# FP4 rounding by an add and a subtract instead of seven comparisons

**Profile.** How to read it: one execution, slowest core, us unless ns; L and a number is a source line. 1 busy time by engine, 2 the same in 40 slices (tenths; PEclk the granted TensorE clock), 3 DMA queues, 4 the chain that set the end, 5 groups by cost and what they waited for, 6 DMA issues and landing times. The chain is left out here.

```text
span 7887.6 us, 99107 instructions
## 1 busy us (share of the span) xinstructions
PE 5650.7 (72%) x32450; PEld 2632.6 (33%) x32450; DVE 4777.4 (61%) x7398; ACT 2235.1 (28%) x2726; POOL 1140.6 (14%) x820
## 2 busy tenths in 40 slices
PE   5558888888888888233368887612788854877777
PEld 2224444444444444122233333411333321222222
DVE  4546556666666666788846666641566654666666
ACT  0012212122121122011134443100344421555555
POOL 0012222222222222000000000035000000000000
PEclk7769889899898998666679998755899975787877
DMA  1034444444444444100022222212222222111121
GB/s 34 28 62 65 61 62 66 66 67 61 60 67 65 67 64 60 24 16 20 15 86 81 85 83 81 75 37 47 83 83 84 80 77 69 48 60 59 49 64 53
DMA packets 496727, 475.87 MB, mean 60 GB/s; under 512 B 70684, under 2 KB 432196, under 8 KB 486532
## 3 DMA queue, kind: packets, MB, share of 16 engines
q1 hardware_dynamic: 489240, 467.56, 28.8%
q0 software_dynamic: 7296, 5.45, 0.5%
HBM read 168.11 MB, written 146.03 MB: 40 GB/s over the span
## 5 line engine op out<-in xcount | busy, mean ns | idle before, releaser
L598 DVE TENSOR_REDUCE a_mx<-a_ps 128x2 f32<-128x1024 f32 (+2 forms) x1320 | 1446.7, 1112 | 685.5 <-PE a_ps L358 467.7
L522 ACT ACTIVATE a_PT<-a_ps 128x1024 f32<-128x1024 f32 x1152 | 1156.5, 1023 | 928.5 <-PE a_ps L370 621.5
L843 PE MATMUL a_ps<-a_qs,a_ks 65*128 65x512 f32 (+3 forms) x2048 | 813.5, 518 | 313.0 <-DMA a_qs<-a_nm 313.0
L960 ACT ACTIVATE a_PT<-a_ps 128x1024 f32<-128x1024 f32 x320 | 326.5, 1020 | 1605.4 <-PE a_ps L845 1605.4
L456 PE MATMUL a_ps<-a_PT,a_V 128*32 128x512 f32 (+3 forms) x6144 | 697.2, 543 | 13.9 <-ACT a_PT L522 12.3
L353 PE MATMUL a_ps<-a_ks,a_qs 48*128 48x512 bf16 (+7 forms) x3168 | 529.7, 359 | 156.5 <-DVE a_mx L598 98.1
L365 PE MATMUL a_ps<-a_qs,a_ks 51*128 51x512 bf16 (+7 forms) x3072 | 500.5, 370 | 172.3 <-DVE a_mx L598 159.2
L1017 DVE TENSOR_REDUCE a_mx<-a_ps 128x2 f32<-128x768 f32 (+3 forms) x390 | 398.8, 1043 | 309.1 <-PE a_ps L836 308.9
L843 PEld LDWEIGHTS a_ps<-a_qs,a_ks 65*128 65x128 f32 x2048 | 369.3, 218 | 636.5 <-DMA a_qs<-a_nm 345.4
L1072 DVE RECIPROCAL a_rec<-a_ps 128x512 f32<-128x512 f32 x128 | 429.7, 3357 | 131.9 <-PE a_ps L858 129.7
L548 POOL CAST a_part<-a_rest 128x512 bf16<-128x512 f32 x108 | 66.0, 611 | 2841.5 <-DVE a_rest L577 1617.5
(11 more groups left out here) (253 smaller groups left out, 8972.9 us busy)
## 6 DMA issues: line engine op xcount, KB each, us to landing
stack<-a_part SPq DMA_DIRECT2D x648, 128.0 KB, 1.8
a_qs<-stack SPq DMA_DIRECT2D x102, 384.0 KB
a_ks<-stack SPq DMA_DIRECT2D x102, 384.0 KB
a_qs<-a_rot SPq DMA_DIRECT2D x132, 256.0 KB, 4.9
a_ks<-a_rot SPq DMA_DIRECT2D x132, 256.0 KB, 5.7
a_khh<-a_hi SPq DMA_DIRECT2D x264, 128.0 KB, 7.7
a_qs<-a_nm SPq DMA_DIRECT2D x1170, 2.0 KB
a_XT<-xnT SPq DMA_DIRECT2D x71, 256.0 KB, 10.4
```

The costliest lines, as they stand in the source:

```text
L522: nc.scalar.activation(PT[:, g % 2, e, :], ps[:, at:at + U], ACT.Exp, scale=scale).then_inc(exp_done, 1)
L598: nc.vector.tensor_reduce(out, src, AX.X, ALU.max).then_inc(mx_done, 1)
L843: pe.matmul(ps[:, a:a + S - kt * P], ks[0:K2, h, kt * P:(kt + 1) * P], qs[0:K2, h, kt * P:S], start=(a % 512 == 0), stop=False, skip_group ...
L960: nc.scalar.activation(PT[:, int(s[1:]), :], ps[:, at:at + U], ACT.Exp, scale=scale).then_inc(act_read, 1)
```

**Starting point.**

| what | before |
|---|---|
| time, median of 3 runs | 7890.85 us (7888.56 to 7904.31) |
| the profiled execution's own time | 7889.35 us |
| its span | 7887.6 us |
| VectorE busy over the span | 4777.4 us (61%) |
| TensorE busy over the span | 5650.7 us (72%) |
| quantise of the first h / of the last h: start of the product that makes v | 3252.8 / 3926.6 us |
| granted TensorE clock, 3240 to 3420 us | 0.63 |
| the same, 4100 to 4400 us (the attention stage that follows) | 0.91 |
| VectorE / TensorE busy in 3240 to 3420 us (180 us) | 149.79 / 62.27 us |

**Task.**

```python
_GRID = [0.0, 0.5, 1.0, 1.5, 2.0, 3.0, 4.0, 6.0]
_MID = [0.25, 0.75, 1.25, 1.75, 2.5, 3.5, 5.0]

def fp4_quant_dequant(x):
    xb = x.reshape(shape[:-1] + (shape[-1] // 16, 16))
    scale = max(abs(xb), axis=-1, keepdims=True) / 6.0
    scale = maximum(scale, 1e-12)
    xn = xb / scale
    idx = searchsorted(_MID, abs(xn))
    return (_GRID[idx] * sign(xn) * scale).reshape(shape)

def fp4_linear(x, w):
    return einsum('bsk,nk->bsn', fp4_quant_dequant(x), fp4_quant_dequant(w))

gate = fp4_linear(x, w_gate)           # w_gate, w_up: 352 x 128
y = fp4_linear(x, w_up)
out = fp4_linear(silu(gate) * y, w_down)   # w_down: 128 x 352
```

**Change tried.**

`quantise` scales v as before, but with a reciprocal that is first multiplied by 1 - 2^-23. It then takes the exponent bits of v, raises that power of two to at least 1, multiplies it by 1.5 x 2^22, adds the result to v and subtracts it again, so that v is rounded to the step of its binade; a last product gives it its scale. The comparisons, the second and third temporary (c) and the separate handling of the sign are gone. The counts NX and NCH only follow the number of chained instructions.

```diff
-        v, a, c = sb("v", [P, QB, BK]), sb("a", [P, QB, BK]), sb("c", [P, 2, QB, BK])
+        v, a = sb("v", [P, QB, BK]), sb("a", [P, QB, BK])
...
-        NX, NCH = 15, T + 15 + 1
+        NX, NCH = 9, T + 9 + 1
...
             link(nc.vector.reciprocal(rsc[0:r, 0:n], scl[0:r, 0:n]))
+            link(nc.vector.tensor_scalar(rsc[0:r, 0:n], rsc[0:r, 0:n], 1.0 - 2.0 ** -23, None, ALU.mult))
             link(nc.vector.tensor_tensor(V, s3, bc(rsc), ALU.mult))
-            link(nc.vector.tensor_scalar(bits(A), bits(V), 0x7FFFFFFF, None, ALU.bitwise_and))
-            gt = lambda out, m, into: nc.vector.scalar_tensor_tensor(out=out, in0=A, scalar=m, in1=into,
-                                                                     op0=ALU.is_gt, op1=ALU.add)
-            link(nc.vector.tensor_scalar(C0, A, 5.0, 2.0, ALU.is_gt, ALU.mult))
-            link(gt(C0, 3.5, C0))
-            link(gt(C0, 2.5, C0))
-            link(nc.vector.tensor_scalar(C1, A, 1.75, None, ALU.is_gt))
-            link(gt(C1, 1.25, C1))
-            link(gt(C1, 0.75, C1))
-            link(gt(C1, 0.25, C1))
-            link(nc.vector.scalar_tensor_tensor(out=C1, in0=C0, scalar=2.0, in1=C1, op0=ALU.mult, op1=ALU.add))
-            link(nc.vector.scalar_tensor_tensor(out=C1, in0=C1, scalar=0.5, in1=bc(scl), op0=ALU.mult, op1=ALU.mult))
-            link(nc.vector.tensor_scalar(bits(V), bits(V), -0x80000000, None, ALU.bitwise_and))
-            return nc.vector.tensor_tensor(bits(d3), bits(C1), bits(V), ALU.bitwise_or)
+
+            link(nc.vector.tensor_scalar(bits(A), bits(V), 0x7F800000, None, ALU.bitwise_and))
+            link(nc.vector.tensor_scalar(A, A, 1.0, 1.5 * 2.0 ** 22, ALU.max, ALU.mult))
+            link(nc.vector.tensor_tensor(V, V, A, ALU.add))
+            link(nc.vector.tensor_tensor(V, V, A, ALU.subtract))
+            return nc.vector.tensor_tensor(d3, V, bc(scl), ALU.mult)
```

More of the change, by code:

```diff
@@ L1365, in quantise @@
             bc = lambda t: t[0:r, 0:n].unsqueeze(2).broadcast_to([r, n, BK])
-            V, A, C0, C1 = v[0:r, 0:n, :], a[0:r, 0:n, :], c[0:r, 0, 0:n, :], c[0:r, 1, 0:n, :]
+            V, A = v[0:r, 0:n, :], a[0:r, 0:n, :]
             bits = lambda t: t.bitcast(I32)
```

**Estimate beforehand.** The prediction took VectorE's quantisation chain to bound the kernel in this stage. Savings of 158 us on h, 56 on x and 15 on the weights sum to 229 us, giving 7662 us, with a range of 7644 to 7680 us.

**Outcome.** The edit saved 3.2% of the run time.

The changed kernel takes 7637.85 us (median of four runs, 7629.43 to 7641.48) against 7889.7 us (7888.33 to 7904.31) beside it: a ratio of 0.9675, with a 95% interval of 0.9658 to 0.9692. That is 252 us less, 23 us more than the sum had.

The account below looks back on a forecast made before the run.

Parts of the forecast that it names:

- the sum: Whole kernel: 158 us from h, 56 from x and 15 from the weights make 229 us less, so 7662 us.
- VectorE's chain of quantisation: Quantisation stage: each instruction waits for the one before, so what leaves the chain leaves the time, until another engine is last.
- that of h: Quantisation of h: five tensor-tensor and two scalar operations go, 9.9 us each time, 158 us over sixteen.
- an add or a subtract of two tensors would cost what a comparison with accumulation costs: Quantisation on VectorE: a tensor-tensor operation lasts as long as a scalar-tensor-tensor one, 1.63 and 1.627 us on h.
- The weights: Weight quantisation: six small tiles at 1.9 us each and about 3 us for the wide one, 15 us together.
- the last wait: Transposes of x: ScalarE's read of their bank ends last, so 3.5 of 4.3 us count; fifteen batches give 52 us.
- the term put at nothing: TensorE in this stage: denser work may lift its clock a little above 0.63 and give some more; no size given.
- the strongest way to end slower: Next attention stage: TensorE granted only 0.63 instead of 0.91, costing about 300 us, so 7960 us; slower had chance 0.01.
- the first x: First batch's quantisation of x: 4 us less, beside the 52 us of the other fifteen batches.

**Why the direction was right and the size too small.**

The main cause of the gain is the one forecast: the stage is bound by VectorE's chain of quantisation, and the chain lost five tensor-tensor operations and two scalar ones per quantisation. The cleanest figure is that of h: from its reduction to its transposes a batch took 21.30 us before and 11.38 us after, 9.92 us less, and 16 batches make 159 us of the 252 us measured. The forecast had 9.9 us and 158 us. With h and the weights changed and x left as it was, the kernel took 0.9787 of the time of before, which is about 168 us less.

That an add or a subtract of two tensors would cost what a comparison with accumulation costs was right: 1.62 to 1.63 us on h for both. An operation with one tensor input took 0.89 us over the same 1408 elements. The Trainium skill, "VectorE: DVE Perf Modes", section "The perf-mode tier table (the rule you actually need)", lets float32 `tensor_scalar` run at twice the rate of `tensor_tensor`. The trace agrees: 427 and 895 ns at 512 and 1408 elements are 0.52 ns an element, 693 and 1627 ns are 1.04, and both pairs leave 0.16 us that does not grow with the size. The change therefore gains by count and not by kind; most of what it removed was of the slow kind.

The weights were right: seven tiles gave 15 us, as forecast.

On x, the forecast said that ScalarE's copy of the transposed, normalised batch would become the last wait, and that only 3.5 of VectorE's 4.3 us would count. The wait is the one named in 12 of the 15 full batches, counted from one h to the next: the transposes of x are released by that copy after a pause of 0.86 us. In the other three VectorE is still the last, after a pause of 1.47 us. The mean gain is 3.15 us, because the stretch from the transposes of h to those of x, which VectorE had held at 13.68 us in every batch, now varies between 9.3 and 11.1 us with the moment at which TensorE's clock rises: the down products took 2.94 us in the three batches where it was at 1.00 from their start, and 4.7 to 5.3 us in the others, where it rose while they ran. This term was 5 us too large over the stage.

The step that failed is the term put at nothing: that denser work may lift TensorE's clock "a little" was said, and it stood in no sum. It was worth 1.92 us a batch, 29 us over the 15 full ones, and it alone takes the time out of the range. Before, TensorE paused 3.5 to 4.35 us ahead of the transposes of x, and the first tile of gate and up then ran at a granted clock of 0.50 for 2.75 us; after, the pause is 0.86 or 1.47 us, the clock is 1.00 and the tile lasts 1.49 us. From the transposes of x to the reduction of h the batches took 9.94 us in the mean and now take 8.02. That the pause does this was shown without touching VectorE: with four idle products per batch on TensorE, two of them held back so that no pause above 1.46 us was left ahead of the transposes of x, the old kernel took 0.9962 of its time (0.9948 to 0.9975), 30 us less, and every full batch took 8.0 us there. With the same four products all issued at once, 2.38 us of pause were left in seven of 15 batches; these took 10.8 to 11.0 us, the others 8.0 us, and the whole gained only 10 us. With x alone changed, the kernel took 0.9895 of its time, 81 us less: 3.52 us of waiting and 1.92 us of clock in each full batch, though the batch still lasted 39.5 us and TensorE was idle for two thirds of it. So the cause is not denser work over the batch, as the forecast put it, but the one short pause. What could be read from the trace of before was a product at 0.50, 1.3 us behind a pause of 4.3 us that the change shortens.

The Trainium skill, "TensorE: Matmul & The Clock Gate", section "HAM oscillation — how this bites in real kernels", describes the same pattern with a DMA wait as the pause: bursts of products with waits between them, each burst starting cold, at half the clock. By that rule the 2.75 us tile of before is a cold start, and the trace agrees in the main: the tile ran at 0.50 behind the pause of 4.29 us and at 1.00 behind the pause of 0.86 us. But the clock was still at 1.00 at the end of that longer pause, and fell in the 1.34 us between it and the tile.

The loss that the forecast named as the strongest way to end slower, a clock of 0.63 in the attention stage that follows, did not come. That stage has a granted clock of 0.91 over its first dense 300 us, before and after.

The account closes to within a few microseconds: 159 us from h, 29 + 47 us from the 15 full batches' x, 5 us from the first x and 15 us from the weights make 255 us, against 252 us of the medians and 260 us of the profiled spans. The forecast had 229 us of it: the clock is the 29 us that it lacked, less the 5 us too many on the wait for x, and h and the first x came out 1 us higher each. The kernel before itself had medians of 7880.85 and 7889.57 us in two groups of runs, so the last few microseconds can't be assigned.

**What to carry to other kernels.**

Where one engine's chain holds up another in every round, count the operations and multiply: on h that part of the forecast, 158 us, came out to a per cent. Then look at what TensorE does right behind the wait that shrinks: if it is the last wait on the path and the products behind it start at the low clock, price them once at the high clock, from rows of the same kernel, and put that into the sum. And when a change shortens the second of two parallel chains, look up how far ahead the other one ends; in the batch read it was 3.5 us, less than the 4.3 us cut, and after the change its own end moved by up to 2.4 us from batch to batch, so that between 2.6 and 4.35 us counted, 3.15 us in the mean.

**What the hardware showed that was not expected.**

Added work made the kernel faster: four products of 128x512 per batch, whose results nobody reads, took 30 us off the kernel before. Pauses of 2.38 us (in the old kernel with the four products issued at once) and 2.86 us (in the changed kernel with the old quantisation for x) ahead of the transposes of x already stood before products at 0.50. In the full batches of the six traces the first tile of gate and up took 2.75 us behind every pause from 2.37 to 4.35 us, and 1.49 us behind every pause of 1.48 us or less. No pause between these two lengths stands in the traces.

The four products issued at once missed their aim in seven of 15 batches, nearly every other one, because the moment at which the clock rose moved between batches: the down products took from 2.94 to 5.07 us, and with them moved the start of the added work. Holding part of the fill back until the other engine was nearly done, so that pauses of 1.46 and 0.66 us stood where 2.38 us had, kept the clock up in all of them.
